# Gated cross-attention and a top-2 expert layer on one core: a ring of 36 weight slots, weights two steps later, fewer VectorE operations, and eight unread products per tile

### Which function is being tuned?

```python
x = x + tanh(g_xattn) * attention(layernorm(x), ctx)        # 2048 tokens of 256, 16 heads of 16, 77 keys
# the expert layer, D 256, 8 experts, F 1024, the best 2 of 8 for each token
p = softmax(x_n @ gate_w); w, idx = top_k(p, 2); w = w / sum(w)
x = x + tanh(g_ffn) * sum_e comb_e * (gelu(x_n @ w1_e) @ w2_e)   # x_n = layernorm(x)
```

### What was edited?

- W has 36 slots; a chunk is loaded four slots behind its halves (AHEAD), and all work on weights moves two steps later (WS). GpSimd takes both chunks in every fourth such step, as before, VectorE one in the others; their counts are kept in two semaphores.
- `hidS`, the split of the hidden layer, moves into the four spare slots of W.
- The layer norm ahead of the queries moves from VectorE to ScalarE, as scale and bias, one step ahead; GpSimd makes the bias.
- Experts are picked from the logits themselves; the weights come from the exponential of the difference of the two best. The parts of routing lie one step earlier, rows 2 and 3 of a group are scattered without the wait for the next group.
- TensorE gets eight products of 128x128 by 512 columns between a tile's values and the queries, into a bank that nothing reads, in the 13 steps that have both.

```diff
-    POOL_LOW = (1,)
+    WS = 2
+    AHEAD = 4
+    POOL_LOW = (2,)
+    KEEP = 8
-        W = sb("W", [P, WCH + 2, 2, F], F16)
+        W = sb("W", [P, WCH + AHEAD, 2, F], F16)
-        hidS = sb("hidS", [P, NS, 2, 512], F16)
+        hidS = setup_view(NS * 512, "spare").bitcast(F16).rearrange("p (q s n) -> p q s n", q=NS, s=2)
...
 # ScalarE
+            def normalise(t):
+                act.wait_ge(shift1_done, 1 if t < NT // 4 else 4)
+                if some(t - 1):
+                    act.wait_ge(xnT_ps, t - 1)
+                act.activation(xn[:, t % 2, :], X[:, t, :], ACT.Identity, scale=rstd1[:, t:t + 1],
+                               bias=shift1[:, t:t + 1]).then_inc(xn_ready, 1)
...
-                    if some(s * 2):
-                        n = act.snap(s * 2)
-                        act.wait_ge(const_made, CONSTS)
-                        act.wait_ge(w_lo, n)
-                    weight_high(1)
-                    weight_high(0)
+                j = s - WS
+                if live(j):
+                    act.wait_ge(w_in[j % 2], j * 8 + 16 - j % 2 * 8)
+                    if j >= AHEAD // 2:
+                        act.wait_ge(w_lo, by_pool(j - AHEAD // 2))
+                        if by_vector(j - AHEAD // 2) > 0:
+                            act.wait_ge(w_lo_v, by_vector(j - AHEAD // 2))
+                    weight_high(j, 1)
+                    weight_high(j, 0)
...
+                if live(s + 1):
+                    normalise(s + 1)
...
 # TensorE
                 if live(tp):
                     values(2).then_inc(o_ps, 1)
+                if live(tp) and live(s):
+                    for n in range(KEEP):
+                        pe.matmul(pP[:, 1, :], ident16[:, :], wqs[:, 0, :, :].rearrange("p k n -> p (k n)"), start=True, stop=True)
...
-                if grp is not None and u == 2:
+                if grp is not None and u == 1:
                     pe.wait_ge(pick_ready, grp + 1)
...
 # VectorE, routing
-            SELECT = 20
+            SELECT = 11
+            SHARE = 14
+            ROUTE = 20
...
-                done(dve.tensor_reduce(V["sum"][:, :], R["exp"][:, :, :], AX.X, ALU.add))
...
-                done(dve.reciprocal(V["rsum"][:, :], V["sum"][:, :]))
...
-                done(dve.tensor_tensor(R["p"][:, :, :], R["exp"][:, :, :], wide(V["rsum"][:, :]), ALU.mult))
...
+                done(dve.tensor_reduce(V["m1"][:, :], lg, AX.X, ALU.max))
...
+                dve.tensor_tensor(V["gap"][:, :], V["m2"][:, :], V["m1"][:, :], ALU.subtract).then_inc(gap_ready, 1)
...
-                if live(s) and u != 2:
-                    dve.wait_ge(rstd1_done, 1 if isinstance(s, int) and s < NT // 4 else 4)
-                    normalise(s, u % 2)
-                if grp is not None and u == 3:
-                    give_slots(grp, s - (2 * UNROLL + 3))
-                if grp is not None and u == 1:
-                    shift_logits(grp, s - (2 * UNROLL + 1))
+                if grp is not None and u == 2:
+                    give_slots(grp, grp * GT)
...
+                if grp is not None and u == 0:
+                    select_experts(grp, grp * GT)
                 if grp is not None and u == 1:
-                    select_experts(grp, s - (2 * UNROLL + 1))
+                    share_out(grp, grp * GT)
```

More of the change, by code:

```diff
@@ L19 @@
 MASKED = -1.0e30
+TAKEN = -1.0e30
 UNROLL = 4
@@ L120, in flamingo_moe_block @@
         kTs = setup_view(NG * B * LK, "prob").bitcast(F16).rearrange("p (s g n) -> p s g n", s=2, g=NG)
-        spare = Wf[:, WCH:WCH + 2, :].rearrange("p n f -> p (n f)")
+        spare = Wf[:, WCH:WCH + AHEAD, :].rearrange("p n f -> p (n f)")
         lent["spare"] = [spare, 0]
@@ L164, in flamingo_moe_block @@
         neghalf = sb("neghalf", [P, NT], F32)
+        nmean1 = sb("nmean1", [P, NT], F32)
+        shift1 = sb("shift1", [P, NT], F32)
         held = sb("held", [P, 1], F32)
@@ L174, in flamingo_moe_block @@
         rt = {n: sb("rt_" + n, [P, GT, E], F32) for n in
-              ("shift", "exp", "p", "eq", "c", "p2", "rank", "s1", "s2", "w1", "w2")}
+              ("eq", "c", "rest", "rank", "s1", "s2", "w1", "w2")}
         rv = {n: sb("rv_" + n, [P, GT], F32) for n in
-              ("max", "sum", "rsum", "m1", "f1", "m2", "f2", "ws", "rws")}
+              ("m1", "f1", "m2", "f2", "gap", "odds", "ws", "rws")}
         chosen = sb("chosen", [P, 2, NT, E], BF16)
@@ L247, in flamingo_moe_block @@
         rstd1_done = sem("rstd1_done")
+        nmean1_done = sem("nmean1_done")
+        shift1_done = sem("shift1_done")
         xn_ready = sem("xn_ready")
@@ L278, in flamingo_moe_block @@
         w_lo = sem("w_lo")
+        w_lo_v = sem("w_lo_v")
         route_done = sem("route_done")
+        gap_ready = sem("gap_ready")
         exp_ready = sem("exp_ready")
@@ L300, in flamingo_moe_block @@
         share_done = sem("share_done")
+        first_share = sem("first_share")
         row_meta = sem("row_meta")
@@ L315, in attention_steps, with by_pool, by_vector @@
             for s in range(NT + 2 * UNROLL):
-                step(s, s % UNROLL, s // UNROLL - 2 if s > 2 * UNROLL and s % UNROLL > 0 else None)
+                step(s, s % UNROLL, s // UNROLL - 2 if s >= 2 * UNROLL else None)
+        def by_pool(j):
+            return sum(2 if n % UNROLL in POOL_LOW else 1 for n in range(j + 1))
+        def by_vector(j):
+            return 2 * (j + 1) - by_pool(j)
         def live(t):
@@ L353, in load_expert @@
                     sp.wait_ge(w_in[0], e * 16)
-                sp.dma_start(Wf[:, at(e * 4 + 2, 2), :], w1r[:, at(e), :, :].rearrange("p o k f -> p (o k) f")
+                sp.dma_start(Wf[:, at(e * 4 + AHEAD, 2), :], w1r[:, at(e), :, :].rearrange("p o k f -> p (o k) f")
                              ).then_inc(w_in[0], 16)
@@ L357, in load_expert @@
                     sp.wait_ge(w_in[1], e * 16)
-                sp.dma_start(Wf[:, at(e * 4 + 4, 2), :].rearrange("p c (f d) -> p c f d", d=D),
+                sp.dma_start(Wf[:, at(e * 4 + AHEAD + 2, 2), :].rearrange("p c (f d) -> p c f d", d=D),
                              w2r[:, at(e), :, :, :].rearrange("p o c f d -> p (o c) f d")).then_inc(w_in[1], 16)
@@ L456, in inverse_deviation @@
                 pool.tensor_tensor(rstd1[:, q], ve1[:, q], neghalf[:, q], ALU.pow).then_inc(rstd1_done, 1)
+                pool.tensor_scalar(nmean1[:, q], mv1[:, q, 0], -1.0, None, ALU.mult).then_inc(nmean1_done, 1)
+                pool.wait_ge(rstd1_done, c + 1)
+                pool.wait_ge(nmean1_done, c + 1)
+                pool.tensor_tensor(shift1[:, q], nmean1[:, q], rstd1[:, q], ALU.mult).then_inc(shift1_done, 1)
             inverse_deviation(0)
@@ L468, in stand_in_rows @@
             def stand_in_rows():
-                pool.wait_ge(w_lo, WCH)
+                pool.wait_ge(w_lo, by_pool(NT - 1))
+                pool.wait_ge(w_lo_v, by_vector(NT - 1))
                 pool.memset(zrows, 0.0).then_inc(zero_made, 1)
@@ L491, in step @@
                     stand_in_rows()
-                if grp is not None and u == 3:
-                    pool.wait_ge(xn2_ready, (grp + 1) * GT)
+                if grp is not None and u == 2:
+                    pool.wait_ge(xn2_ready, min(s - GT, NT))
                     pool.wait_ge(slots_ready, grp + 1)
@@ L501, in step @@
                     scatter(1, grp)
[L502 to L505, removed]
+                if grp is not None and u == 3:
                     pool.wait_ge(xn2_ready, min(s - GT, NT))
[L507 to L515, removed]
+                    scatter(2, grp)
+                    pool.wait_ge(xn2_ready, min(s - GT + 1, NT))
+                    scatter(3, grp)
                 if s == 1:
@@ L527, in step @@
                     pool.tensor_tensor(rstd2[:, a, :], ve2[:, a, :], neghalf[:, 0:1], ALU.pow).then_inc(rstd2_done, 1)
+                j = s - WS
+                if live(j):
+                    pool.wait_ge(w_scaled, j + 1)
+                    for c in (1, 0) if j % UNROLL in POOL_LOW else (1,):
+                        for n in range(0, F, PIECE):
+                            ins = pool.tensor_tensor(W[:, j * 2 + c, 1, n:n + PIECE], Wf[:, j * 2 + c + AHEAD, n:n + PIECE],
+                                                     W[:, j * 2 + c, 0, n:n + PIECE], ALU.subtract)
+                        ins.then_inc(w_lo, 1)
             attention_steps(pool, step)
@@ L565, in _ @@
             act.wait_ge(qb_done, 1)
+            def normalise(t):
[4 more added lines that the diff above has]
+                               bias=shift1[:, t:t + 1]).then_inc(xn_ready, 1)
+            normalise(0)
             def step(s, u, grp):
@@ L581, in probabilities_out, with weight_high @@
                     last.then_inc(pt_sb, 1)
-                def weight_high(c):
-                    act.activation(W[:, at(s * 2 + c), 0, :].rearrange("p o f -> p (o f)"),
-                                   Wf[:, at(s * 2 + c + 2), :].rearrange("p o f -> p (o f)"),
```

(101 more changed lines are left out.)

### Where does the old version spend its time?

The page is one execution under the profiler, slowest core; times in us unless marked ns, Lnnn a source line. Parts: engine busy times, 40 slices in busy tenths (PEclk is TensorE's granted clock), DMA queues, the critical chain, the costliest instruction groups (busy, mean ns, idle before and its releaser), DMA issues.

```text
span 463.7 us, 10378 instructions
## 1 busy us (share of the span) xinstructions
PE 368.3 (79%) x3458; PEld 322.9 (70%) x3458; DVE 271.8 (59%) x692; ACT 191.5 (41%) x348; POOL 177.6 (38%) x258
## 2 busy tenths in 40 slices
PE   0634886988788698810799999999999999999990
PEld 0524775877677577710599998999989998877770
DVE  1279876798997998772355555544444455543320
ACT  1355867685676575200333333333333333132210
POOL 7238325445484576375002223333322222241221
PEclk9965959586686669555599999999999999999996
DMA  5997980000021021134302222223333322231201
GB/s 175 317 376 251 364 283 11 13 13 13 12 84 47 0 72 60 46 118 165 94 26 47 47 47 47 47 49 52 56 55 62 49 36 36 36 59 26 24 13 23
DMA packets 31143, 38.84 MB, mean 84 GB/s; under 512 B 3435, under 2 KB 27960, under 8 KB 31096
## 3 DMA queue, kind: packets, MB, share of 16 engines
q1 hardware_dynamic: 22856, 28.38, 19.3%
q0 software_dynamic: 7248, 9.72, 11.7%
q10 hardware_dynamic: 992, 0.09, 0.2%
HBM read 25.28 MB, written 12.90 MB: 82 GB/s over the span
## 4 chain that ended last, share of the span: by engine, by line
PE 59%; DVE 17%; issue 8%; POOL 5%; DMA 4%; ACT 3%; SPq 1%; POOLq 0%; DVEq 0%; ACTq 0%
PE pS L873 24%; PE pP L892 22%; PE pO L732 4%; POOL W L513 3%; DVE mx L1107 2%; DMA prob<-in_v_b 2%; POOL token_rows L485 2%; DVE prob L1114 2%; PE pT L798 2%; DVE qT L1174 1%; ACT W L585 1%; DVE xn L1062 1%; PE pP L723 1%; PE pO L850 1%; PE pO L787 1%
## 5 line engine op out<-in xcount | busy, mean ns | idle before, releaser
L540 POOL DMA_INDIRECT out<-rows,blk_tok x39 | 60.9, 1563 | 179.6 <-ACT rows L661 150.7
L873 PE MATMUL pS<-probT,W 128*128 128x256 f16 (+1 forms) x1104 | 116.3, 261 | 0.0
L873 PEld LDWEIGHTS pS<-probT,W 128*128 x1104 | 98.7, 99 | 14.8 <-issue 0.7
L892 PE MATMUL pP<-W,hidS 128*128 x936 | 105.9, 273 | 3.4 <-issue 2.9
L892 PEld LDWEIGHTS pP<-W,hidS 128*128 128x128 f16 x936 | 90.8, 98 | 15.0 <-issue 4.3
L1266 DVE CAST hidS<-prob 128x512 f16<-128x512 f32 x78 | 33.6, 431 | 96.7 <-PE pP L892 78.6
L513 POOL TENSOR_TENSOR W<-W 128x256 f16<-128x256 f32 x80 | 54.4, 713 | 71.7 <-ACT W L639 71.6
L652 ACT ACTIVATE prob<-pS 128x512 f32<-128x512 f32 x78 | 46.7, 598 | 60.4 <-PE pS L873 60.4
L1268 DVE TENSOR_TENSOR hidS<-prob,hidS 128x512 f16<-128x512 f32 x78 | 54.0, 693 | 2.7
L661 ACT ACTIVATE rows<-pP,blk_w 128x256 f32<-128x256 f32 x39 | 16.8, 472 | 93.2 <-PE pP L892 93.2
L732 PE MATMUL pO<-vbd,probT 128*128 128x51 f32 (+1 forms) x320 | 50.6, 318 | 0.0
(11 more groups left out here) (170 smaller groups left out, 379.7 us busy)
## 6 DMA issues: line engine op xcount, KB each, us to landing
W<-in_w SPq DMA_DIRECT2D x16, 1024.0 KB, 5.9
rows<-token_rows SPq DMA_DIRECT2D x39, 132.5 KB, 2.5
X<-in_x SPq DMA_DIRECT2D x4, 512.0 KB, 10.7
out<-X SPq DMA_DIRECT2D x16, 128.0 KB, 1.7
token_rows<-W SPq DMA_DIRECT2D x8, 132.5 KB, 3.0
out<-rows,blk_tok POOLq DMA_INDIRECT x39, 3.9
token_rows<-rows,sloti POOLq DMA_INDIRECT x32, 2.6
prob<-in_wkT SPq DMA_DIRECT2D x1, 256.0 KB
```

What stands on the lines that cost most here:

```text
L540: pool.indirect_dma_start(out=out[:, :], out_offset=bass.IndirectOffsetOnAxis(ap=blk_tok[:, n:n + 1], axis=0), in_=yb[:, i % 2, h, :], in_ ...
L873: mm = pe.matmul(hbank[s % NS][:, m * w:(m + 1) * w], We[:, at(e), k, ws, f * P:(f + 1) * P].rearrange("p o n -> p (o n)"), xT[:, xp, k, : ...
L892: mm = pe.matmul(ybank[i % 2][:, h * D:(h + 1) * D], hidS[:, s % NS, hp, m * w + h * P:m * w + (h + 1) * P], We[:, at(e), 2 + f // (KF // ...
```

### How long did it take before?

| | before |
|---|---|
| median of 3 runs (lowest, highest) | 464.54 us (461.52, 466.48) |
| the profiled execution, its span | 465.59 us, 463.7 us |
| TensorE matmul, VectorE, ScalarE, GpSimd busy | 79%, 59%, 41%, 38% of the span |
| mean granted TensorE clock | 0.844 |

### Did it help?

Slower: a run takes 2.6% more time than it did.

The kernel after takes 475.63 us (473.39 to 476.34, four runs) against 463.03 us (461.31 to 466.48, four runs) for the kernel before beside it: a ratio of 1.0262, 95% interval 1.0219 to 1.0305. It is slower by 2.6%, where 450 us was predicted. Ratios and intervals here leave out runs over 1.5% above the fastest of the same kernel; medians and ranges are of all runs. The profiled execution took 475.59 us, its span 473.8 us.

What follows compares the result with a forecast made beforehand. VectorE was taken as nearest to a bound in the attention steps, 9.7 falling to 8.7 us, with 9.3 us a step assumed for mutual waits. 464.5 - 14 (steps) - 3 (routing) + 3 (first steps) = 450.5 us; range 437 to 468 us.

Steps and rivals of the forecast that it cites:

- The larger ring and the lighter VectorE make a step 1.2 us shorter: Attention steps: the ring ends ScalarE's wait for GpSimd, VectorE sheds work; 10.5 to 9.3 us a step, 14 us in all.
- The products stay under VectorE's bound, so they cost nothing beyond 3 us in the first steps: Attention steps: TensorE rises from 5.5 to 7.2 us a step with the products, still under VectorE's 8.7 us.
- The clock stays up: TensorE, attention steps: condition for the eight products costing 1.7 us a step at full clock, not 3.4 us at half.
- The first steps pay 3 us for the products: First steps, which ran at about 7 us each: the added products cost 3 us back.
- The shorter routing gives 3 us behind the last tile: Behind the last tile: the shorter routing saves about 3 us.
- The strongest way to the other side: Attention steps: clock falls, products add 3.4 us in half of 13 steps, 1.7 in the rest; about 482 us; slower, chance 0.14.

### Why was the prediction wrong?

The main cause of the measured outcome is the place of the eight unread products: ahead of the query products, with ScalarE's normalisation and weight scaling behind the queries and ahead of the copies of the transposed probabilities that TensorE needs in the next step. TensorE and ScalarE then take turns instead of working side by side. With the products moved behind the queries and nothing else changed, the kernel took 455.53 us instead of 475.63; with the products left in place and only ScalarE's normalisation and scaling moved ahead of its wait for the queries, it took 459.94 us. In the 13 steps that hold the products, ScalarE waited 36.8 us for the queries in the kernel after, and 2.3 us with the products moved.

The loss reaches the time in two parts. With the products moved, the 13 steps took 121.9 us for 139.2. Of these 17.3 us, 7.0 are TensorE's idle time (15.7 to 8.7 us) and 10.4 are shorter work on TensorE, 3.8 for the products and 6.6 for the rest, at a granted clock of 0.88 for 0.82. So more than half of what the place costs shows as work at a lower clock and not as waiting.

- *The larger ring and the lighter VectorE make a step 1.2 us shorter.* Right, but for the size and for the condition. ScalarE's wait for GpSimd's subtraction, 11.3 us in the 13 steps before, is gone. Without the products the 13 steps took 117.7 us for 128.9, 0.86 us a step, to 9.05 us; the step before was 9.9 us on the mean and not the 10.5 us read off two steps of the timeline. VectorE was no bound of 9.7 us a step: its 108.8 us in the 13 steps are 8.4 us a step, and it shed 0.5 us a step (0.7 us without the products) where 1.0 us was forecast. The normalisation that it gave up took 0.58 us a tile on the mean where one row of 0.72 us was read. The kernel with all of the change but the products took 454.93 us, ratio 0.9784 (0.9700 to 0.9867). Which of its parts brings the gain wasn't run.
- *The products stay under VectorE's bound, so they cost nothing beyond 3 us in the first steps.* This is the step that failed. It compared busy times, 7.2 us of TensorE with 8.7 us of VectorE, and left out the order: what stands behind the products in TensorE's order and who waits for it. In the kernel after TensorE was busy 9.5 us a step and VectorE 7.8 us, and the step was 10.7 us where 9.3 us was forecast. With the products one place later the step is 121.9 / 13 = 9.4 us, which meets the forecast's 9.3 us by luck: TensorE is busy 8.7 us of it and VectorE 7.9 us, so TensorE is the nearer to a bound there and not VectorE.
- *The clock stays up.* It didn't: 0.82 in the 13 steps, against 0.76 without products and 0.88 with them moved. So the products cost 2.8 us a step and not 1.7. The clock may in part be an effect of the waits: with ScalarE's work moved ahead and with the products moved, it rose with the same eight products (0.87 and 0.88) as TensorE's idle time fell from 15.7 to 10.3 and 8.7 us. That the waits lower it wasn't tested by a run of its own.
- *The first steps pay 3 us for the products.* Right: from the scores of step 2 to those of step 5, 28.8 us for 25.6, and 26.2 us without the products. Not foreseen was that step 2 comes 2.7 us earlier.
- *The shorter routing gives 3 us behind the last tile.* Right by itself and given back: from the last logits to the first up product 24.4 us for 27.1, but the last logits came 11.3 us after the last values for 6.1, since four scatters stand in GpSimd's order ahead of the last tile's inverse deviation. With that put ahead of the scatters VectorE's wait for it fell from 6.44 to 0.96 us; the kernel took 472.82 us, too near to 475.63 us to tell apart.
- *The strongest way to the other side* had the clock falling, TensorE holding the pace at half clock, little of the gain realised, and 482 us. It is near in size, but its own terms don't give it: the products at its prices are 33 us, and 464.5 + 33 = 498 us, so that 482 us needs 16 of the 17 us that the forecast gains elsewhere, and not little of them. It counts TensorE's own time and not the turns that TensorE takes with ScalarE; by the runs the products' 36.1 us in the kernel after cost 20.7 us there and nothing that can be told from noise one place later. Its chance was put at 0.14.

Two theories fell on the way. That the products' 36.1 us are the loss fell when the same products cost only 0.65% in the kernel before (467.24 us), and when they cost nothing that the runs can tell behind the queries (455.53 us for 454.93 us without them). That they pay for themselves by the clock wherever they stand fell with the 454.93 us without them, against 475.63 us.

### What carries over to other kernels?

Filler work on an engine was priced here by what stands behind it in that engine's order, not by the engine's busy share: put it behind the last result that another engine waits for, not ahead of it. Before work is moved to another engine, look at which of its waits that work will stand behind: work that needs nothing from the wait belongs ahead of it. When one part of a change gains alone and another is nearly free alone, test them together: here a gain of 2% and a cost of 0.65% made a loss of 2.6%.

### What did the runs show of the hardware?

Eight unread products of 512 columns took 1.89 us where the granted clock was 1.00 from their start to their end, that is 2.4 GHz, and 3.62 us where it was 0.50, that is 1.2 GHz. Of the 13 groups in the kernel after six took 1.89 us, six 3.62 us, and one 3.09 us. The Trainium skill, page "TensorE: Matmul & The Clock Gate", section "Wait — 56ns, not 53.3ns?", gives 215.7 and 426.7 ns from start to start for 512 columns at the two levels. The trace agrees: in the chain of waits of the kernel after, eight are 3.41 us at the lower level and 1.73 us at the upper, 0.426 and 0.216 us each.

```profile
84.64 3.41 PE pP L827 x8
...
95.80 1.73 PE pP L827 x8
```

The granted clock swung between its levels, 0.82 on the mean of the 13 steps, with TensorE busy 123.56 of 139.23 us and no single wait over 1.7 us. The same page's section "A second HAM failure mode: psum-queue depth-cycling" says of another kernel that frequent short idle times between groups of products let the clock swing. The trace after is in line with that, with 10.0 us of waits for the copies in 12 pieces at a clock of 0.82, and 1.1 us in 3 pieces at 0.88 with the products moved. No run here varied the waits alone.
